# Two-layer routed FFN on one core: waits for last copies moved to the next use of the bank, and the first routed tiles ahead of the rotation's products

## The diff under test

It takes TensorE's waits from the ends of the routed parts, dense blocks and masked weights and sets waits on the same semaphores ahead of the instructions that use the bank again. The product to `rot` goes to bank 4 in place of 7. The rotation's two pair products and their copies move into the routed part's step 1, behind the transposes (TensorE) and the weight copy (VectorE) of the first tiles.

```diff
@@ VectorE: exponentials @@
-                for j in range(2):
-                    dve.wait_ge(s_rp, j + 1)
-                    V.tensor_copy(m(PU_, j), ps[6 + j][:, :]).then_inc(s_rc, 1)
@@ VectorE: routed, step, behind the weight copy @@
+                    if l == 0 and st.i is None and st.k == W1_LAG:
+                        for j in range(2):
+                            dve.wait_ge(s_rp, j + 1)
+                            V.tensor_copy(PU_[:, j, :, :].rearrange("p k c -> p (k c)"), ps[6 + j][:, :]).then_inc(s_rc, 1)
@@ VectorE: rotation @@
-                V.tensor_copy(rot[:, :, :].rearrange("p k c -> p (k c)"), ps[7][:, :]).then_inc(s_rc, 1)
+                V.tensor_copy(rot[:, :, :].rearrange("p k c -> p (k c)"), ps[4][:, :]).then_inc(s_rc, 1)
@@ TensorE: entry @@
+                    if l == 1 and st.k == 1:
+                        pe.wait_ge(L[0].doc, 1 + NT)
@@ TensorE: exponentials @@
                 for g in LATER:
                     pe.wait_ge(s_scaled, g + 1)
+                    if g == LATER[1]:
+                        pe.wait_ge(L[0].doc, 1 + GROUP * DENSE_BEFORE[0])
                     turned(ps[4 + g], A2_[:, g]).then_inc(s_tr, 1)
...
-
+                return turns
+
+            def rotation_pairs(turns):
                 pe.wait_ge(s_sqtc, GENS * turns + 2)
                 product(ps[6], A_[:, 1], AT_[:, 0]).then_inc(s_rp, 1)
@@ TensorE: masked_weights @@
-                pe.wait_ge(L[0].oc, TILES[0])
-                product(ps[7], PU_[:, 0], PU_[:, 1]).then_inc(s_rp, 1)
+                product(ps[4], PU_[:, 0], PU_[:, 1]).then_inc(s_rp, 1)
                 for q in range(NWCHUNK):
                     pe.wait_ge(s_wmul, q + 1)
                     for a in range(2):
-                        if q == NWCHUNK - 1 and a == 1:
+                        if q == 2 and a == 0:
                             pe.wait_ge(s_rc, 3)
+                        if q == 3 and a == 0:
+                            pe.wait_ge(L[0].oc, TILES[0])
...
-                pe.wait_ge(s_wev, 2 * NWCHUNK)
+                pe.wait_ge(s_wev, 2 * NWCHUNK - 2)
@@ TensorE: routed @@
                         transpose2(ps[s], q_row[:, s, :], y.qt)
+                    if l == 0 and st.i is None and st.k == 1:
+                        rotation_pairs(turns)
                     if st.has(OUT_LAG):
...
+                        if l == 1 and st.i is None and t == 0:
+                            pe.wait_ge(y.doc, 1 + GROUP * DENSE_BEFORE[1])
...
                 pipeline(pe, TILES[l], STORE_LAG, step)
-                pe.wait_ge(y.oc, TILES[l])
@@ TensorE: dense @@
                     pe.wait_ge(y.ranked, 2)
+                    if after_routed:
+                        pe.wait_ge(y.oc, TILES[l])
+                        if l == 0:
+                            pe.wait_ge(s_wev, 2 * NWCHUNK)
                     for j in range(4):
...
-                pe.wait_ge(y.doc, 1 + 4 * (blocks[-1] + 1))
@@ TensorE: the order of the parts @@
-            exponentials()
-            routed(0)
+            turns = exponentials()
+            routed(0, turns)
             masked_weights()
-            dense(0, range(DENSE_BEFORE[0], NBLK))
+            dense(0, range(DENSE_BEFORE[0], NBLK), None, True)
...
-            dense(1, range(DENSE_BEFORE[1], NBLK))
+            dense(1, range(DENSE_BEFORE[1], NBLK), None, True)
```

More of the change, by code:

```diff
@@ L1571, in masked_weights, with routed @@
                     for a in range(2):
-                        if q == NWCHUNK - 1 and a == 1:
+                        if q == 2 and a == 0:
                             pe.wait_ge(s_rc, 3)
+                        if q == 3 and a == 0:
+                            pe.wait_ge(L[0].oc, TILES[0])
                         mm(ps[2 * q + a][:, :], kron, wch[q][:, a * 512:(a + 1) * 512], start=True, stop=True
                            ).then_inc(s_wmm, 1)
-                pe.wait_ge(s_wev, 2 * NWCHUNK)
-            def routed(l):
+                pe.wait_ge(s_wev, 2 * NWCHUNK - 2)
+            def routed(l, turns=None):
                 y = L[l]
@@ L1621, in routed, with dense @@
                 pipeline(pe, TILES[l], STORE_LAG, step)
-                pe.wait_ge(y.oc, TILES[l])
-            def dense(l, blocks, between=None):
+            def dense(l, blocks, between=None, after_routed=False):
                 y = L[l]
```

## What the kernel has to compute

```python
# layer 0, y = x through a LoRA-adapted linear map that depends on the batch
xn = layernorm(y)
abel = gelu(xn @ aw1 + ab1) @ aw2 + ab2                      # dense, 1024 hidden
nonabel = rotate(moe(xn))                                    # top 2 of 6 experts, 512 hidden
#   rotate: four times x = x @ expm(gens[i])
gate = sigmoid(concat(abel, nonabel) @ gc_w + gc_b)
x = x + y + abel * (1 - gate) + nonabel * gate
# layer 1, z = x through masked weights mixed by the batch's condition, + bias
w_bot = einsum('bg,got->bot', cond, weight * mask)
z = x @ w_bot + bias
routed = sum over the top 2 of 14 experts of gate * silu(rms(z) @ w1) @ w2
shared = sum over 2 experts of silu(rms(z) @ w1) @ w2        # dense
x = x + routed + shared
```

## Where the time went without the edit

| what | value |
|---|---|
| median of 3 runs (lowest, highest) | 692.64 us (691.61, 695.57) |
| the profiled execution, its own time | 695.27 us |
| its span in the trace | 693.5 us |
| TensorE matmul busy | 664.8 us (96%) |
| VectorE, ScalarE, GpSimd busy | 337.2, 169.4, 180.2 us |
| chain that ended last: TensorE's share | 90% |
| mean granted TensorE clock | 0.99 |

### Profiler output for the unedited kernel

The page is one execution under the profiler, slowest core; times in us unless marked ns, Lnnn a source line. Parts: engine busy times, 40 slices in busy tenths (PEclk is TensorE's granted clock), DMA queues, the critical chain, the costliest instruction groups (busy, mean ns, idle before and its releaser), DMA issues.

```text
span 693.5 us, 12856 instructions
## 1 busy us (share of the span) xinstructions
PE 664.8 (96%) x3643; PEld 540.5 (78%) x3644; DVE 337.2 (49%) x908; ACT 169.4 (24%) x377; POOL 180.2 (26%) x239
## 2 busy tenths in 40 slices
PE   8799999989999999999989889989999999999997
PEld 6576678778999999556768647579999999996756
DVE  5655896646544444407477480024444444441063
ACT  1355412212222222031146540201111111111120
POOL 2542377105000000476023307720000000002770
PEclk9999999999999999999999999999999999999999
DMA  8996532472222221379730244221122222221361
GB/s 324 393 388 198 185 129 100 160 274 83 68 68 76 68 68 61 104 213 380 297 122 1 97 208 160 106 76 62 61 76 68 68 76 68 68 68 56 104 188 46
DMA packets 60429, 93.88 MB, mean 135 GB/s; under 512 B 9712, under 2 KB 51568, under 8 KB 57072
## 3 DMA queue, kind: packets, MB, share of 16 engines
q1 hardware_dynamic: 54256, 76.73, 32.0%
q0 software_dynamic: 6144, 16.79, 7.7%
HBM read 59.42 MB, written 34.08 MB: 135 GB/s over the span
## 4 chain that ended last, share of the span: by engine, by line
PE 90%; SPq 3%; DVE 3%; DMA 2%; issue 1%; ACT 1%; DVEq 0%; POOL 0%; ACTq 0%
PE ps L1596 21%; PE ps L1612 21%; PE ps L1652 14%; PE ps L1640 14%; PE ps L1364 5%; PE ps L1520 4%; PE ps L1432 3%; PE ps L1488 2%; PE ps L1503 2%; PE ps L1467 2%; DMA units<-in_units 2%; SPq L504 1%; PE ps L1574 1%; DVE units L1136 1%; DMA z_all<-queue 1%
## 5 line engine op out<-in xcount | busy, mean ns | idle before, releaser
L1596 PEld LDWEIGHTS ps<-ring 128*128 128x128 f32 x1312 | 160.4, 193 | 8.8 <-issue 3.1
L1596 PE MATMUL ps<-ring 128*128 128x128 f32 x1312 | 161.4, 277 | 4.0 <-DVE ring L1229 2.4
L1612 PE MATMUL ps<-units,ring 128*128 x656 | 155.3, 380 | 1.0 <-ACT ring L837 0.5
L1612 PEld LDWEIGHTS ps<-units,ring 128*128 128x128 f32 x656 | 118.3, 190 | 14.7 <-issue 2.0
L697 POOL DMA_INDIRECT z_all<-answer,pos_i x32 | 31.3, 977 | 306.0 <-DMA answer<-ring 296.8
L1652 PE MATMUL ps<-units,ring 128*128 128x256 f32 x448 | 99.6, 384 | 2.2 <-issue 2.2
L1640 PE MATMUL ps<-znt,units 128*128 (+1 forms) x224 | 98.6, 597 | 2.2 <-DVE units L1205 1.0
L1652 PEld LDWEIGHTS ps<-units,ring 128*128 128x128 f32 x448 | 86.2, 193 | 17.6 <-issue 5.9
L1640 PEld LDWEIGHTS ps<-znt,units 128*128 128x128 f32 x224 | 42.6, 192 | 54.2 <-issue 53.2
L672 POOL DMA_INDIRECT queue<-z_all,pos_i x64 | 66.8, 1044 | 60.1 <-DVE table L1083 41.2
L1229 DVE TENSOR_SCALAR ring<-units,col 128x512 f32 x90 | 39.7, 483 | 64.6 <-PE ps L1596 50.7
(11 more groups left out here) (169 smaller groups left out, 653.1 us busy)
## 6 DMA issues: line engine op xcount, KB each, us to landing
units<-in_units SPq DMA_DIRECT2D x24, 1024.0 KB, 12.3
z_all<-queue SPq DMA_DIRECT2D x82, 128.0 KB, 2.0
answer<-ring SPq DMA_DIRECT2D x82, 128.0 KB, 1.7
queue<-units SPq DMA_DIRECT2D x1, 5760.0 KB, 19.9
queue<-ring SPq DMA_DIRECT2D x1, 4736.0 KB, 31.9
units<-in_x_cols SPq DMA_DIRECT2D x4, 512.0 KB, 8.9
res<-in_x_rows SPq DMA_DIRECT2D x4, 512.0 KB, 10.8
units<-in_w1c SPq DMA_DIRECT2D x4, 512.0 KB, 5.3
```

Source lines behind the costliest of these rows:

```text
L1596: i = mm(ps[2 + s][:, c * P:(c + 1) * P], q_w1[:, s, k * HID + c * P:k * HID + (c + 1) * P], q_col[:, s, k, :], start=(k == 0), stop=(k == ...
L1612: i = mm(ps[6 + s][:, 0:D], q_hidc[:, s, c, :], flat[:, bass.ds(at + W2_AT + c * D, D)], start=(c == 0), stop=(c == HC - 1))
```

## A guess before measuring

The prediction took TensorE, busy 96% of the span, to bound the kernel. Its terms, 3.4 + 0.3 - 0.5 = 3.2 us, took 692.64 to 689.4 us, with a range of 687.2 to 691.8.

## Timing with the edit

The kernel needs nearly the same time, 0.39% less.

The changed kernel takes 691.81 us (median of 16 runs, 687.84 to 694.55); the kernel before, run beside it, took 694.32 us (median of 16, 691.61 to 697.47). The ratio is 0.9961 with a 95% interval of 0.9943 to 0.998: about 2.7 us less, 0.4% (the two medians differ by 2.5). The profiled execution took 692.58 us, its span is 690.8 us.

A forecast was written before the change was run, and what follows sets the result against it.

The forecast's parts named there:

- the chance of "within 0.5%": Whole kernel: a 0.49 chance that its time stays within 0.5% of the kernel before; faster 0.45, slower 0.06.
- the borders: Ends of routed parts, dense blocks and masked weights: TensorE's waits for VectorE's last copies leave the path, 3.4 us less.
- the abel waits: Two waits for abel copy L1293, 1.0 us together: only 0.3 gained, as VectorE and ScalarE carry the chain behind the second.
- The reordering: Head of the first routed part: no gain; later pair copies delay masked weights and tile 3's load, about 0.5 us lost.
- in each place the new wait stands several microseconds of TensorE work later, when the copy is long done: At the listed borders: the moved waits find VectorE's copy finished, taking 3.4 us off the path.
- the five waits that were summed to 3.4 us: Around the masked weights 0.7 and 1.0 us; second layer dense to dense 0.5, dense to routed 0.5, routed to dense 0.7.
- Around the masked weights 1.7 us: Behind the first routed part: L1520 waits 0.7 us for the last output copy, the next dense block 1.0 for masked weights.
- the last border: Second layer, routed part to dense block: TensorE's wait for VectorE's last copy goes, 0.7 us gained.
- the two terms of 0.5 us in layer 1: Second layer, dense block to dense block and dense block to routed part: each wait goes, 0.5 us gained apiece.
- The rival to slower: Border waits move to VectorE's next copy and the delayed tile load grows another microsecond: about 694 us; chance of slower 0.06.

## Review

### Why the prediction came out nearly right

The forecast was 3.2 us less; about 2.7 were measured, with the sign, the size and the chance of "within 0.5%" in line. (In the joint runs the kernel before took 694.32 us and not the 692.64 on which the forecast of 689.4 stood, which is why the 691.81 of the changed kernel lies at the range's upper bound of 691.8.) That the sum is so close is in part luck. In the two traces the borders gave about 4.1 us, more than the 3.7 forecast with the abel waits; the head of the first routed part lost about 2.2 and not 0.5; and about 0.8 us of the difference between the spans, on balance, come from neither, chiefly from a single gap of 0.50 us, with a slower product behind it, in the trace of the kernel before.

**The main cause.** TensorE is busy 96% of the span, and the change takes away its waits for VectorE's last copies at the borders of parts. With these moved waits alone the kernel took 690.59 us against 694.83 (ratio 0.9944, interval 0.9924 to 0.9964). The reordering of the first routed tiles, alone, gave 1.0012 (0.9994 to 1.0029): no gain. The whole change lies at 0.9961.

**The borders, forecast at 3.4 us.** The step "in each place the new wait stands several microseconds of TensorE work later, when the copy is long done" held: of the five waits that were summed to 3.4 us, none is left. Single terms were off both ways. Around the masked weights 1.7 us were forecast and 1.92 gained, with 0.27 more in the first dense group, since the first products behind an idle stretch took longer (14.00 us against 13.73). The same addition makes the last border 0.95 us and not 0.7. On the other side, of the two terms of 0.5 us in layer 1, dense block to dense block and dense block to routed part, only one reached the end: the routed part behind them starts when GpSimd's 32 scatters into the queue, one every 1.27 us, are through and the first tile is loaded, and TensorE, 2.6 us early, waited 2.44 us for that load. The distance from the start of the last scatter to the first hidden product tells what the two are worth together: 8.14 us before and 8.12 with the reordering alone; 7.59 with the change, and 7.53 to 7.86 in the three other kernels with the moved waits. So the two borders gave some 0.5 us together. Which of them gave it cannot be told: before, TensorE ended its dense blocks at 459.81 and waited 0.5 us for VectorE, and the load, as far behind the last scatter as in the change (4.59 us), would let the transposes begin at 459.80, so that either of the two alone brings TensorE to the load. And in the trace of the kernel before the 0.5 us could be had only because the outputs of a dense block ran at a lower clock (15.74 us, against 14.05 in the change): by an estimate from these numbers its TensorE would else have begun the routed part's transposes at 460.31 - 1.69 = 458.62, ahead of the load's 459.80, and the two borders would have given nothing.

**The waits for the abel copy, forecast at 0.3 us.** The first gave 0.38 us (the products behind it start at 108.99 and not 109.46, and 0.09 of that was there in the dense block ahead, 93.06 against 93.15). The second gave nothing: the first transposes of layer 1's entry began 1.2 us earlier (348.15 against 349.33), but its first rotation product, released by ScalarE, began at 350.32 against 350.83, just the 0.5 by which the dense blocks had ended earlier. The prediction had put the limit of this wait there, in the chain through VectorE and ScalarE.

**The reordering, forecast at a loss of 0.5 us.** The mechanism was right: the early tiles do not help, because SyncE issues tile 3's load behind the wait for both pair copies and behind two 512 KB loads. With the masked weights' loads one tile step later, so that tile 3's load is issued ahead of the wait for the pair copies, the kernel took 687.03 us (ratio 0.9884, interval 0.9858 to 0.991), clearly less than with the change as it was made. The size was right for the delay itself (0.3 us in the trace of the change, 0.4 with the reordering alone). What the forecast left out is that the idle time, gathered into one wait of 2.49 us, can bring the clock down: in the profiled execution of the change the granted clock in the five microseconds from 147 was 0.66, the first output product ran largely at the lower level, 1.2 of 2.4 GHz (3.62 us in place of 1.99), and the head lost 1.6 us more. That is the mis-sized term: 0.5 us forecast, about 2.2 in that trace (0.3 of delay, 1.6 of clock, 0.2 in small gaps behind). It is not in every execution: with the reordering alone the wait was 2.65 us, the clock 1.00 and the product 1.99 us. With eleven matmuls that nothing reads inside the wait the product took 1.99 us and the kernel 689.57 us (ratio 0.9925, interval 0.9899 to 0.9951), which overlaps the result of the change.

The mean granted clock of every execution shows that the fall in the traced one was no single accident. It was 0.9892 over the sixteen executions of the change, 0.9927 over the ten with the moved waits alone, and 0.9947 over the six with the wait filled; with the reordering alone it was 0.9902 over twelve, against 0.9921 over 21 of the kernel before. By an estimate that takes lost clock as lost time, 0.0035 of a span of 690 us is about 2.4 us; the times with and without the reordering differ by about 1.2 us (0.9961 against 0.9944). Where in the span the clock fell in the executions without a trace, and so the exact price of the reordering, stays open.

The rival to slower, waits that only move on and a load that comes still later, happened in part: one border's gain moved into the wait for layer 1's first tile, and the wait at tile 3 grew from 0.41 to 2.49 us. It did not outweigh the rest, for the load itself came no later (142.38 against 142.51 us); TensorE merely arrived earlier.

The Trainium skill, page "TensorE: Matmul & The Clock Gate", section "HAM oscillation — how this bites in real kernels", describes matmuls between waits for DMA whose clock falls back in the wait. This case's traces agree in one instance (0.66 behind 2.49 us of waiting) and show another without it (1.00 behind 2.65 us).

### What to carry to other kernels

On an engine that is busy nearly all the time, list its waits at the borders of parts, and for each ask what releases the next part: a border gains only where this engine, and not another's chain (here a row of scatters, or a load), ends last there. When work is moved earlier, follow the issuing order of the DMA queue as well: a load that stands behind somebody else's wait does not move, and one line that issues it first was worth more here than the rest of the reordering. Gathering small idle stretches into a long one can cost clock on top.

### What the runs showed of the hardware

- The lower clock level behind a wait is not certain. Ahead of the output products of layer 1's first dense block TensorE idles for 2.21 us in the kernel before and in the changed one alike; the granted clock in the four microseconds from 414 was 0.84 before and 1.00 after. The block's outputs took 15.74 us at the one and 14.05 at the other, which is where most of TensorE's early arrival ahead of layer 1's routed part came from. With the moved waits alone they took 14.05 us behind 2.21 us of idle time, and with the wait at tile 3 filled 15.74 behind 2.20, so the moved waits do not decide it.
- The mean granted clock of an execution goes with its time: of the sixteen executions of the changed kernel the three at 0.985 and 0.986 took 694.16 to 694.55 us, the three at 0.993 took 687.84 to 689.75.
- An idle stretch costs more than its length even at full clock: the first 32 matmuls of a dense block took 14.00 us behind an idle stretch and 13.73 without one, with a granted clock of 1.00 in both.
- A 128 KB tile load, 2.0 us in the median, took about 4.6 us when two 512 KB loads were issued in the microsecond ahead of it. The Trainium skill, page "DMA: Bandwidth & Descriptors", section "Issuing engines are not separate DMA queues", says that DMAs run on the same 16 engines and interleave there, whichever engine started them. All three loads were started by SyncE here, so the trace shows only the sharing: the DMA share was 0.96 in the 2.4 us in which TensorE waited for the small load.
